# Second mixer: softmax weights split in SBUF and turned by a transposing DMA

**Profiler page.** How to read it: one execution, slowest core, us unless ns; L and a number is a source line. 1 busy time by engine, 2 the same in 40 slices (tenths; PEclk the granted TensorE clock), 3 DMA queues, 4 the chain that set the end, 5 groups by cost and what they waited for, 6 DMA issues and landing times. The chain is left out here.

```text
span 1445.8 us, 23882 instructions
## 1 busy us (share of the span) xinstructions
PE 1177.2 (81%) x8656; PEld 809.7 (56%) x8656; DVE 1030.0 (71%) x2206; ACT 733.5 (51%) x1254; POOL 589.1 (41%) x594
## 2 busy tenths in 40 slices
PE   5479786797867979589669999598888898699996
PEld 2347653476435765367436666456565656366665
DVE  4567778877777867777867665468787878576654
ACT  4554555545645536445266666244444443466662
POOL 2042525425054441544404566604342424035746
PEclk9879988898988979889879999889999999799999
DMA  6000000000000000000042200000000000330301
GB/s 214 1 0 2 1 1 1 0 2 1 2 1 1 2 1 1 0 1 2 1 135 84 64 4 1 5 7 1 1 2 0 0 0 0 103 103 8 111 23 44
DMA packets 29778, 33.69 MB, mean 23 GB/s; under 512 B 4114, under 2 KB 24726, under 8 KB 29542
## 3 DMA queue, kind: packets, MB, share of 16 engines
q1 hardware_dynamic: 29254, 31.69, 7.0%
q10 hardware_dynamic: 416, 0.59, 0.1%
HBM read 28.08 MB, written 4.19 MB: 22 GB/s over the span
## 5 line engine op out<-in xcount | busy, mean ns | idle before, releaser
L1609 DVE TENSOR_TENSOR e_hp<-e_ps,e_hp 128x512 f16<-128x512 f32 x128 | 88.1, 689 | 81.6 <-ACT e_ps L1428 81.5
L83 PE MATMUL e_ps<-e_w,e_hp 128*128 128x256 f16 x512 | 139.6, 273 | 3.3 <-DVE e_hp L1609 2.7
L85 PE MATMUL e_ps<-e_w,e_hp 128*128 128x256 f16 x512 | 139.6, 273 | 0.0
L84 PE MATMUL e_ps<-e_w,e_hp 128*128 128x256 f16 x512 | 139.6, 273 | 0.0
L1427 ACT ACTIVATE e_hp<-e_ps,e_b 128x512 f16<-128x512 f32 x128 | 88.8, 693 | 66.2 <-PE e_ps L85 63.9
L771 POOL TENSOR_TENSOR m_region_f<-m_sq_buf,m_region_f 128x512 f16<-128x512 f32 x32 | 67.2, 2130 | 113.1 <-ACT m_sq_buf L601 113.1
L83 PE MATMUL e_ps<-e_uf,e_w 128*128 128x512 f16 x256 | 99.5, 389 | 7.4 <-DVE e_uf L1584 7.4
L84 PE MATMUL e_ps<-e_uf,e_w 128*128 128x512 f16 x256 | 99.3, 388 | 0.0
L85 PE MATMUL e_ps<-e_uf,e_w 128*128 128x512 f16 x256 | 99.1, 387 | 0.0
L1428 ACT ACTIVATE e_ps<-e_ps,e_b 128x512 f32<-128x512 f32 x128 | 84.8, 662 | 0.0
L659 ACT ACTIVATE m_region_h<-m_ps 128x512 f32<-128x512 f32 x64 | 38.1, 596 | 88.2 <-PE m_ps L439 88.1
(11 more groups left out here) (391 smaller groups left out, 3830.6 us busy)
## 6 DMA issues: line engine op xcount, KB each, us to landing
e_s<-in_e_w SPq DMA_DIRECT2D x32, 512.0 KB, 4.1
out<-X SPq DMA_DIRECT2D x7, 512.0 KB, 2.9
X<-in_x SPq DMA_DIRECT2D x3, 1024.0 KB, 5.3
e_sb<-in_e_b SPq DMA_DIRECT2D x16, 128.0 KB, 6.0
X<-in_x SPq DMA_DIRECT2D x2, 512.0 KB, 6.8
m_region_h<-in_blocks SPq DMA_DIRECT2D x1, 1024.0 KB, 10.6
m_xa<-in_w_up ACTq DMA_DIRECT2D x1, 512.0 KB, 5.9
m_xa<-in_w_up SPq DMA_DIRECT2D x1, 512.0 KB, 8.3
```

The source lines that it names most:

```text
L83: pe.matmul(out, a[0], b[0], start=start, stop=False)
L84: pe.matmul(out, a[0], b[1], start=False, stop=False)
L85: return pe.matmul(out, a[1], b[0], start=False, stop=stop)
L1609: dve.tensor_tensor(hp[:, h % 2, 1, j, :], bank(i)[:, :], hp[:, h % 2, 0, j, :], ALU.subtract).then_inc(h_lo, 1)
```

**Timings so far.**

| what | value |
|---|---|
| median time | 1452.67 us |
| profiled execution, its own time | 1447.61 us |
| its span | 1445.8 us |
| busy over the span: PE, DVE, ACT, POOL | 81%, 71%, 51%, 41% |
| busy from 1110 to 1135 us (25 us of the attention): PE, DVE, ACT, POOL | 24.83, 18.95, 7.95, 9.45 us |
| busy from 1050 to 1110 us (60 us of the second mixer): PE, DVE, ACT, POOL | 52.22, 50.72, 29.94, 25.79 us |
| granted TensorE clock in both stretches | 1.00 of full speed |
| matmuls of a mix, 24 a tile | start 0.10 to 0.11 us apart |
| matmuls of the logits, 12 a tile | start 0.21 to 0.22 us apart |

**Computes.**

```python
nrm = jnp.sqrt(jnp.sum(x * x, axis=-1, keepdims=True))
nf = x / jnp.maximum(nrm, L2_EPS)
A = jnp.einsum('bnc,cd,bmd->bnm', nf, adj_w, nf)
A = 5.0 * (A - jnp.max(A, axis=-1, keepdims=True))
A = jax.nn.softmax(A, axis=-1)
h = jnp.einsum('bmc,dc->bmd', x, affine_w) + affine_b
h = jnp.einsum('bnm,bmc->bnc', A, h)
# layer norm of h over the channels, leaky ReLU
```

**Patch.** The exponential is taken twice from the logits in PSUM: first into 16 bits, which are the high parts, then as before into 32 bits with the row sum. VectorE subtracts the high parts on the left half of the row and GpSimd on the right half, both in SBUF. A transposing DMA on SyncE's queue moves the 128 x 2048 16-bit values (512 KB) of a tile's high and low parts into the turned layout, and the mix waits for it. The transposes on TensorE, ScalarE's copies and VectorE's subtractions from PSUM go. On GpSimd the subtraction of the next tile stands ahead of the output work of this one. The renamed semaphores are left out of the diff.

```diff
@@ -1741,6 +1741,7 @@
         h32 = sb("h32", [P, 3, C])
         h16 = sb("h16", [P, 2, NT, C], F16)
         pr = sb("pr", [P, 2, S])
+        p16 = sb("p16", [P, 2, 2, S], F16)
         pt16 = sb("pt16", [P, 2, 2, NT, P], F16)
         y = sb("y", [P, 2, C])
         un = sb("un", [P, NT, C])
@@ -1752,14 +1753,18 @@
 ...
         ENDS = (0, 4, 6, 7)
+        def turned(b, n):
+            return (pt_odd if n % 2 else pt_even), 16 * (b * (NT // 2) + n // 2 + 1)
         block = stage.enter_context(nc.Block())
@@ -1770,6 +1775,21 @@
             sp.dma_start(ln_g[:, :], A["ln_g"].broadcast_to([P, C])).then_inc(w_in, 16)
             sp.dma_start(ln_b[:, :], A["ln_b"].broadcast_to([P, C])).then_inc(w_in, 16)
             sp.wait_ge(w_in, 48)
+            def turns(b, first):
+                for n in range(NT):
+                    if not (first and n < 2):
+                        sp.wait_ge(o_full, b * NT + n - 1)
+                    sp.wait_ge(p_lo, b * NT + n + 1)
+                    sp.wait_ge(p_low, b * NT + n + 1)
+                    sp.dma_start_transpose(pt16[:, n % 2, :, :, :].rearrange("p a m t -> p (a m) t"),
+                                           p16[:, n % 2, :, :].rearrange("p a t -> p (a t)")
+                                           ).then_inc(turned(b, n)[0], 16)
+            for b in range(B):
+                turns(b, b == 0)
+            sp.wait_ge(pt_even, 16 * B * NT // 2)
+            sp.wait_ge(pt_odd, 16 * B * NT // 2)
         @block.tensor
         def _(pe):
@@ -1828,20 +1848,9 @@
                                          k == 0, k == KC - 1)
                     t.then_inc(a_full, 1)
-                def turn(n):
-                    pe.wait_ge(p_ready, b * NT + n + 1)
-                    for g in range(2):
-                        if n >= 1:
-                            pe.wait_ge(pt_lo, b * 2 * NT + 2 * n + g - 1)
-                        for j in range(4):
-                            t = pe.transpose(ps[g][:, j * P:(j + 1) * P], pr[:, n % 2, (4 * g + j) * P:(4 * g + j + 1) * P],
-                                             K["ident"])
-                        t.then_inc(pt_full, 1)
                 def mix(n):
-                    pe.wait_ge(pt_lo, b * 2 * NT + 2 * n + 2)
+                    pe.wait_ge(*turned(b, n))
                     if n == 0:
                         pe.wait_ge(h_lo, b * NT + NT)
                     if n == 1 and not first:
@@ -1863,7 +1872,6 @@
                         sums(b - 1)
                     if n >= 1:
                         mix(n - 1)
-                    turn(n)
                 mix(NT - 1)
             front(0, True)
@@ -1924,17 +1932,16 @@
                     sums_norm(b - 1, range(4, NT))
                 for n in range(NT):
                     act.wait_ge(mx_ready, b * NT + n + 1)
+                    if first and n < 2:
+                        pass
+                    else:
+                        act.wait_ge(*turned(b, n - 2))
+                    act.activation(p16[:, n % 2, 0, :], pa[n % 2][:, :], ACT.Exp, bias=nmx[:, n % 2:n % 2 + 1],
+                                   scale=5.0).then_inc(p_hi, 1)
                     if n >= 2:
-                        act.wait_ge(pt_full, b * 2 * NT + 2 * n - 2)
                         act.wait_ge(y_stats, b * NT + n - 1)
                     act.activation(pr[:, n % 2, :], pa[n % 2][:, :], ACT.Exp, bias=nmx[:, n % 2:n % 2 + 1],
                                    scale=5.0, accum_out=ssum[:, n % 2:n % 2 + 1]).then_inc(p_ready, 1)
-                    if n >= 2:
-                        act.wait_ge(o_full, b * NT + n - 1)
-                    for g in range(2):
-                        act.wait_ge(pt_full, b * 2 * NT + 2 * n + g + 1)
-                        act.activation(pt16[:, n % 2, 0, 4 * g:4 * g + 4, :].rearrange("p m t -> p (m t)"),
-                                       ps[g][:, :], ACT.Identity).then_inc(pt_hi, 1)
                     if n in (5, 6) and not last:
                         for r in range(4 * (n - 5), 4 * (n - 5) + 4):
                             normalise(b + 1, r)
@@ -1981,10 +1988,18 @@
                 pool.tensor_tensor(urstd[:, r], uvar[:, r], K["neg_half"][:, r], ALU.pow).then_inc(u_rstd, 1)
             def attention(b, first, last):
+                def low_right(n):
+                    pool.wait_ge(p_ready, b * NT + n + 1)
+                    pool.tensor_tensor(p16[:, n % 2, 1, HALF:S], pr[:, n % 2, HALF:S], p16[:, n % 2, 0, HALF:S],
+                                       ALU.subtract).then_inc(p_low, 1)
                 if not first:
                     sums_add(b - 1)
+                low_right(0)
                 for n in range(NT):
+                    if n + 1 < NT:
+                        low_right(n + 1)
                     if last and n == NT - 1:
                         last_root(0)
                     pool.wait_ge(y_stats, b * NT + n + 1)
@@ -2127,13 +2142,10 @@
                     dve.tensor_scalar(nmx[:, n % 2:n % 2 + 1], mx[:, n % 2:n % 2 + 1], -5.0, None,
                                       ALU.mult).then_inc(mx_ready, 1)
-                def low_weights(n):
-                    for g in range(2):
-                        dve.wait_ge(pt_hi, b * 2 * NT + 2 * n + g + 1)
-                        dve.tensor_tensor(pt16[:, n % 2, 1, 4 * g:4 * g + 4, :].rearrange("p m t -> p (m t)"),
-                                          ps[g][:, :],
-                                          pt16[:, n % 2, 0, 4 * g:4 * g + 4, :].rearrange("p m t -> p (m t)"),
-                                          ALU.subtract).then_inc(pt_lo, 1)
+                def low_left(n):
+                    dve.wait_ge(p_ready, b * NT + n + 1)
+                    dve.tensor_tensor(p16[:, n % 2, 1, 0:HALF], pr[:, n % 2, 0:HALF], p16[:, n % 2, 0, 0:HALF],
+                                      ALU.subtract).then_inc(p_lo, 1)
                 def out_stats(n):
@@ -2156,7 +2168,7 @@
                 for n in range(NT):
                     if n + 1 < NT:
                         row_max(n + 1)
-                    low_weights(n)
+                    low_left(n)
                     if n == 1 and not first:
                         sums_read(b - 1)
                     if not last:
```

More of the change, by code:

```diff
@@ L1754, in mixer1 @@
         names = ("w_in w_hi w_ready x_stats x_rstd n2_ready n_scale nf_scale nf_ready nt_full nf_hi nf_lo "
-                 "gf_full gf_hi gf_lo hf_full h_ready h_hi h_lo a_full mx_ready p_ready pt_full pt_hi pt_lo o_full "
+                 "gf_full gf_hi gf_lo hf_full h_ready h_hi h_lo a_full mx_ready p_hi p_ready p_lo p_low pt_even pt_odd o_full "
                  "y_stats y_rstd y_norm y_aff u_stats u_rstd u_ready u_added us_full us_read row_full "
@@ L1758, in mixer1 @@
         (w_in, w_hi, w_ready, x_stats, x_rstd, n2_ready, n_scale, nf_scale, nf_ready, nt_full, nf_hi, nf_lo,
-         gf_full, gf_hi, gf_lo, hf_full, h_ready, h_hi, h_lo, a_full, mx_ready, p_ready, pt_full, pt_hi, pt_lo,
+         gf_full, gf_hi, gf_lo, hf_full, h_ready, h_hi, h_lo, a_full, mx_ready, p_hi, p_ready, p_lo, p_low, pt_even, pt_odd,
          o_full, y_stats, y_rstd, y_norm, y_aff, u_stats, u_rstd, u_ready, u_added,
```

**After the run.** Slower: a run takes 2.6% more time than it did.

The changed kernel takes 1491.31 us (median; 1486.41 to 1493.03) against 1452.12 us: 1.0264 times as long, 95% interval 1.024 to 1.0289. The profiled execution took 1491.44 us with a span of 1489.6 us, 43.8 us more than the span before. 39.6 us of these lie between the first turned block of the second mixer and its last sums; the rest lies outside it, where the code is the same.

The account below looks back on a forecast made before the run. The prediction took VectorE to set the pace before and a new chain through the DMA after. Steady tiles 18 us plus heads 28 us, perhaps a fifth hidden, made about 40 us slower: 1493 us, range 1450 to 1565.

Parts of the forecast that it names:

- new chain: Second mixer: two periods must hold mix, statistics, exponential, GpSimd's subtraction, hand-overs (7.8 us) plus the DMA; period 6.9 us.
- its own terms for TensorE: Second mixer's tile before the change: 2.6 us logits, 2.6 us mix, some 1.1 us transposes, said to be less than VectorE.
- The DMA: Transposing 512 KB DMA between subtraction and mix: guessed at 6 us, as plain ones landed in 4.1 us.
- counter-case: DMA lands in 3 us, period falls to 5.5 us, heads cost under 16 us, time near 1445 us; faster given 0.16.
- GpSimd's subtraction: One added GpSimd subtraction per tile of the second mixer, put at 2.1 us from an operation of the same shape.
- hand-overs: Passing of work along the new chain within two periods of the second mixer: 0.4 us.
- Half the subtraction in SBUF: VectorE's added subtraction on half the row per tile: estimated at 0.75 us from 0.417 us for half the length.
- The 5.5 us a tile: VectorE's work per tile of the second mixer after the change, about 5.5 us, from a pace of 6.15 us.
- The first mix of a batch: Head of each batch: mix some 7 us later behind GpSimd's subtraction and DMA, four times, 28 us, perhaps a fifth hidden.
- the steady tiles: Some 24 tiles of the second mixer, each 0.75 us longer at a 6.9 us period: 18 us more.
- The end of a batch: After a batch's last exponential: the prediction gave no term for it.

**Why the total was right and its parts were not.**

The main cause of the slowdown is the round trip through the transposing DMA, which stands between the subtraction and the mix: with all 32 DMAs still running but the mix not waiting for them (it multiplied constant weights), the kernel took 1446.7 us in place of 1491.3 us, and 1452.1 us was the time before. The second cause is the half of the subtraction that GpSimd took: with the whole row on VectorE and the DMA kept, the kernel took 1467.7 us. The two lengthen one chain and do not add: with both taken away it took 1436.0 us, and not the 1423 us of the sum. The forecast was 1493 us, with 40 us more than before; that it came within 2 us is luck, as two of its terms were too large and the largest share of the loss was not in it.

Point by point:

- **What decides.** The prediction held that a new chain of mix, statistics, exponential, subtraction and DMA has to fit into two tiles, and that this, and not the work of an engine, sets the pace. That held: a steady tile took 7.16 us, where 6.9 was forecast, though the logits and the mix leave TensorE some 5.2 us of work in it. With both costs off the chain a tile took 6.12 us, the pace of before; the 16 us by which this kernel is faster than before lie mostly at the heads of the batches (36.0 us in all four against 49.9). What set the pace before was misread: the prediction named VectorE and said that TensorE needs less, but its own terms for TensorE (2.6, 2.6 and 1.1 us) add up to 6.3 us, no less than the 6.15 us of a tile, and in the three tiles that it looked at TensorE sat idle for 0.2 us.
- **The DMA.** It was guessed at 6 us and landed in 3.6 us, 3.8 us from the end of the subtraction to the mix. The prediction's counter-case, a DMA of 3 us, was to end near 1445 us. The DMA came close to it and the time did not, as other terms were missing.
- **GpSimd's subtraction.** It was put at 2.1 us, after an operation of the same shape, and took 1.15 us (1.23 on average). What the sum left out is that it starts late: 3.34 us after the exponential in the steady tile measured, behind GpSimd's scaling of an earlier output and a root for the next batch, and VectorE's statistics start 1.24 us after the mix. In the fourth batch, which has no next one to prepare, it starts 1.7 us after the exponential, and third to last exponential grew by 2.0 us where the third batch grew by 4.0; VectorE has less to do there too, so this alone does not prove the root to be the cause. The 2.6 us too many for the DMA with its hand-overs and about 1 us too many for the subtraction stand against these 4.6 us, and the two periods came out at 14.56 us where 13.8 us were forecast. This is one step that failed: the chain was summed by durations, without the wait in each engine's program order.
- **VectorE.** Half the subtraction in SBUF was estimated at 0.75 us. Where it ran by itself it took 0.68 us, but on average 1.05 us, as GpSimd's half runs beside it; the whole row without GpSimd's half took 1.28 us on average. Giving half away saved VectorE 0.23 us a tile, and in return it was held up in other operations (a 0.16 us one took 1.12 us). The 5.5 us a tile that were forecast for it were not the pace of the changed kernel; where the mix did not wait for the DMA and GpSimd kept its half, tiles came below that in the fourth batch alone, 5.26 us apart from the third to the sixth exponential.
- **Heads and ends.** The first mix of a batch was forecast 7 us later, a fifth of it hidden, 22 us in all; in the third batch it came 4.1 us later, and the heads of the four batches (first to third exponential) grew by 10.1 us. For the steady tiles 18 us were forecast, and they grew by 12.5. The end of a batch was put at nothing, without a reason, and this step failed most: from the last exponential to the next front, or to the last sums, the four batches grew by 14.9 us, in the third from 7.51 to 11.60 us. There TensorE's next front stands behind the last mixes, and these wait for the DMA: without that wait the ends sum to 43.0 us in place of 55.1, and with the whole row on VectorE and the wait kept to 55.8. The fronts, up to the first exponential, grew by 2.1 us. Too much at two places and nothing at the third made up for each other.
- **The clock.** The prediction did not speak of it. Eleven mixes ran at a lower clock behind a wait, 21.2 us in excess, which looks like half of the loss. With extra matmuls in the waits 28 of the 32 mixes ran at the full clock, and the kernel took 1486.7 us, 4.6 us less. The heads and the steady tiles gave back 8.3 us, and the ends took 7.8 more, where now the last mix of each batch was slow. So the slower clock costs some 8 us by this estimate, less than half of the excess; how much the extra matmuls themselves held up was not measured apart.

What stays open is how GpSimd's 23.6 us divide between its late start and its hindrance of VectorE. Of what the mixer gained with the whole row on VectorE, 24.7 us in the profiled executions, 15.4 us lie at the heads. There, in the last three batches, GpSimd's half had begun 3.2 us after the exponential, behind the row sums, and VectorE's whole row began 0.1 us after it, so that the late start is the likelier part; this is argued and not shown. Subtracting earlier on both engines left the time at 1489.1 us: the hindrance moved to the next operation, and VectorE, which now waited for exponentials, came later to the statistics. Subtracting the whole row earlier on VectorE gave 1471.2 us, no better than in the old place.

**What to carry to other kernels.**

When work moves from an engine to a DMA, sum the chain from one use of a buffer to its next, with the wait in each engine's program order in it, and set that against as many periods as there are buffers: here 14.56 us had to go into two tiles of 6.15. Then sum the end of each batch as well, where nothing is left to hide the DMA behind: here it was the largest share, 14.9 of 39.6 us. A total that comes out right says nothing of its terms: look up each in the trace after. And before half an operation goes to GpSimd, compare what VectorE saves with what it loses beside it: here 0.23 us a tile against up to 1 us in one operation.

**What the runs showed of the hardware.**

VectorE and GpSimd, both reading SBUF, held each other up: an operation of VectorE on 128x8 values with two inputs in SBUF took 1.117 us beside a 1.15 us subtraction of GpSimd, and 0.159 us without it, and the same subtraction of GpSimd took 1.69 us where VectorE's of 0.68 us had begun 0.01 us earlier. The Trainium skill, page "SBUF — State Buffer", section "SBUF: two separate sides", says that the two engines share a pair of ports which one instruction locks to its end, and that an operation of VectorE with two SBUF inputs needs it against a GpSimd operation that reads SBUF. The traces agree: all three times the small operation ended 0.02 us after GpSimd's subtraction.

The transposing DMA of 512 KB inside SBUF landed in 3.6 us, sooner than the plain 512 KB loads from memory of the same execution (4.3 us). In the changed kernel no bytes moved in the first 1.18 us after the issue at 1155.19, then the 512 KB in 2.02 us, and none after (stretch, its length, busy us and instructions of each engine, granted clock, DMA share, GB/s):

```profile
1155.19:1156.37 1.18, 1.18 (x7) 0.42 (x5) 0.97 (x5) 0.00 (x0) 0.00 (x0) 1.00 0.00 0
1156.37:1158.39 2.02, 0.21 (x1) 0.00 (x0) 1.51 (x5) 1.21 (x2) 1.10 (x2) 1.00 1.14 259
1158.39:1158.89 0.50, 0.00 (x1) 0.01 (x1) 0.50 (x2) 0.00 (x0) 0.36 (x2) 1.00 0.00 0
```

The Trainium skill, page "DMA: Bandwidth & Descriptors", section "Latency and other measured facts", gives 261 GB/s for a transposing DMA with a non-contiguous middle dimension, measured on one kernel; an estimate from it is 2.0 us for the transfer of 512 KB. The trace agrees, with 259 GB/s.
